# Half of the attention probabilities transposed by VectorE blocks and a DMA over DRAM in place of TensorE

### What is the reference?

```python
x = x + L0_xattn(layernorm(x), ctx)      # (4, 256, 256)
x = x + L0_ffn(layernorm(x))             # 1024 wide, 2:4 sparse
x = x + L1_xattn(layernorm(x), ctx)
x = x + L1_ffn(layernorm(x))             # 8 merged experts, 96 wide

# L1_xattn, 16 heads, ctx of 256 rows x 64
scores = einsum('bhsr,bhlr->bhsl', q_r, k_r)
attn = softmax(scores, axis=-1)
ctx_c = einsum('bhsl,bld->bhsd', attn, kv_rope)
ctx_lat = einsum('bhsd,hkd->bshk', ctx_c, w_kc_kv)
out = ctx_lat.reshape(b, s, H * K) @ Wo.T
```

### What does the change do?

The two units of a context step go two ways. The odd unit is transposed by TensorE as before, eight transposes. The even unit's exponentials are written in blocks of 32 columns (buffer `P0` as query-column block q, key half t, head h, 32); VectorE transposes all 32x32 blocks of the buffer in one instruction; SyncE stores the result to a DRAM area, one unit of 512 KB, and loads it back in four pieces that regroup the blocks across partitions into `PT`. `PT` has three buffers in place of two. The context copy moves from VectorE to ScalarE. The orders of all engines are arranged anew, the loads at the start and the expert loads between the stores and loads of the probabilities included.

```diff
+            def spill(w):
+                sp.wait_ge(t_out, w + 1)
+                sp.dma_start(spill_area[w], Tb[w % 2][:].rearrange("p q t h s -> p q (t h s)")).then_inc(spilled[w % 2], 16)
+
+            def fetch(w):
+                sp.wait_ge(spilled[w % 2], 16 * (w // 2 + 1))
+                if w == 2:
+                    sp.wait_ge(ffn_D, NB)
+                if w >= 3:
+                    sp.wait_ge(pv_ready, w - 2)
+                for q in range(4):
+                    sp.dma_start(PT[w % 3][32 * q:32 * q + 32, 0].rearrange("p b t h s -> p b (t h s)"),
+                                 spill_area[w][:, q].rearrange("(b p) e -> p b e", b=4)).then_inc(ld_pt[w % 3], 16)
...
+            def pt_high(w):
+                act.wait_ge(pt_ready, 2 * w + 2)
+                if w >= 3:
+                    act.wait_ge(pv_ready, w - 2)
+                act.activation(PT[w % 3][:, 1, :, 1].rearrange("p b h s -> p h b s"),
+                               bank[:, 5, :].rearrange("p (h b s) -> p h b s", h=4, b=4), ACT.Copy).then_inc(pt_out1, 1)
...
             def exponential(u):
                 act.wait_ge(sc_max, u + 1)
                 if u >= 2:
-                    act.wait_ge(pt_ready, 2 * u - 2)
+                    act.wait_ge(*((pt_ready, u - 1) if u % 2 else (t_out, u // 2)))
                 for h in range(4):
-                    last = act.activation(Pb[u % 2][:, h, :], bank[:, 2 * (u % 2) + h // 2, (h % 2) * S:(h % 2 + 1) * S],
-                                          ACT.Exp, bias=negmax[:, u % 4, h:h + 1], accum_out=rowsum[:, u % 4, h:h + 1])
+                    at = bank[:, 2 * (u % 2) + h // 2, (h % 2) * S:(h % 2 + 1) * S]
+                    if u % 2 == 0:
+                        at = at.rearrange("p (t q s) -> p q t s", t=2, q=4)
+                    last = act.activation(Pb[1][:, h, :] if u % 2 else Pb[0][:, :, :, h, :], at, ACT.Exp, bias=negmax[:, u % 4, h:h + 1], accum_out=rowsum[:, u % 4, h:h + 1])
...
+            def block_transpose(w):
+                dve.wait_ge(p_norm, 2 * w + 1)
+                if w == 0:
+                    dve.wait_ge(ffn_D, NB - 1)
+                if w >= 2:
+                    dve.wait_ge(spilled[w % 2], 16 * (w // 2))
+                dve.transpose(Tb[w % 2][:].rearrange("p q t h s -> p (q t h s)"),
+                              Pb[0][:].rearrange("p q t h s -> p (q t h s)")).then_inc(t_out, 1)
...
-            def probs_transpose(u):
-                pe.wait_ge(p_norm, u + 1)
+            def probs_transpose(w):
+                pe.wait_ge(p_norm, 2 * w + 2)
...
             def context(w):
                 b = w // 4
-                pe.wait_ge(pt_out0, 2 * w + 2)
-                pe.wait_ge(pt_out1, 2 * w + 2)
+                pe.wait_ge(ld_pt[w % 3], 64 * (w // 3 + 1))
+                pe.wait_ge(pt_out0, w + 1)
+                pe.wait_ge(pt_out1, w + 1)
...
                             last = pe.matmul(bank[64 * j:64 * j + 64, 6, c * S:(c + 1) * S], KVN[:, 2 * b + lt, :],
-                                             PT[w % 2][:, lt, 2 * j + c, :], start=(lt == 0), stop=(lt == 1))
+                                             PT[w % 3][:, :, :, lt, 2 * j + c, :].rearrange("p i b s -> p (i b) s"), start=(lt == 0), stop=(lt == 1))
```

The last attention steps of TensorE's order, before and after:

```diff
-            scores(30)
-            probs_transpose(27)
-            attn_out(2, 1)
-            probs_transpose(28)
-            context(13)
-            scores(31)
-            probs_transpose(29)
-            moe_gate(0)
-            probs_transpose(30)
-            context(14)
-            probs_transpose(31)
-            moe_gate(1)
-            context(15)
+            scores(30)
+            context(12)
+            scores(31)
+            attn_out(2, 1)
+            probs_transpose(14)
+            moe_gate(0)
+            context(13)
+            moe_gate(1)
+            probs_transpose(15)
+            context(14)
+            moe_up(0)
+            context(15)
```

More of the change, by code:

```diff
@@ L192, in two_layers @@
         ld_wgu = [sem(f"ld_wgu{j}") for j in range(4)]
+        spilled = [sem(f"spilled{i}") for i in range(2)]
+        ld_pt = [sem(f"ld_pt{i}") for i in range(3)]
+        spill_area = nc.dram_tensor("spill_area", (UNITS // 2, P, 4, S), F32).ap()
         stored = sem("stored")
@@ L345, in _, with router_load, expert_load @@
             expert = [sp.value_load(dom[0:1, g:g + 1], min_val=0, max_val=NE - 1) for g in range(NG)]
[L347 to L350, removed]
+            def router_load():
+                sp.wait_ge(x_done, 8)
+                for t in range(2):
+                    sp.dma_start(stageM[:, t, 0:NE], ins["gwT"][:, t, :]).then_inc(ld_moe, 16)
+            def expert_load(g):
                 for s in range(2):
@@ L354, in _, with down_load @@
                                  ins["gup"][bass.ds(expert[g], 1), s].rearrange("a p t c -> p (a t) c")).then_inc(ld_moe, 16)
-            for g in range(NG):
+            def down_load(g):
                 done = 0
@@ L362, in _ @@
                     done += k
+            def spill(w):
[10 more added lines that the diff above has]
+                                 spill_area[w][:, q].rearrange("(b p) e -> p b e", b=4)).then_inc(ld_pt[w % 3], 16)
+            spill(0)
+            fetch(0)
+            spill(1)
+            router_load()
+            expert_load(0)
+            fetch(1)
+            expert_load(1)
+            spill(2)
+            expert_load(2)
+            fetch(2)
+            spill(3)
+            down_load(0)
+            fetch(3)
+            spill(4)
+            fetch(4)
+            spill(5)
+            expert_load(3)
+            spill(6)
+            fetch(5)
+            down_load(1)
+            expert_load(4)
+            expert_load(5)
+            fetch(6)
+            spill(7)
+            down_load(2)
+            expert_load(6)
+            expert_load(7)
+            fetch(7)
+            spill(8)
+            fetch(8)
+            down_load(3)
+            spill(9)
+            fetch(9)
+            spill(10)
+            down_load(4)
+            fetch(10)
+            spill(11)
+            fetch(11)
+            spill(12)
+            fetch(12)
+            down_load(5)
+            spill(13)
+            spill(14)
+            down_load(6)
+            down_load(7)
+            fetch(13)
+            fetch(14)
+            spill(15)
+            fetch(15)
             for t in range(NB * TT):
@@ L478, in _ @@
             scale(12)
+            rope(2, 3)
+            rope(3, 0)
             scale(13)
@@ L488, in _ @@
             scale(19)
+            rope(3, 2)
             rope(3, 3)
@@ L708, in _ @@
             magnitude(1, 0)
-            magnitude(1, 1)
[L710 to L715, removed]
+            fold_out("T3")
+            fold_out("G5")
+            sim_softmax(3)
+            silu(2, 0)
+            silu(2, 1)
+            ln_high(6)
+            magnitude(1, 1)
+            fold_out("M3")
             magnitude(2, 0)
-            ln_high(6)
             magnitude(2, 1)
@@ L719, in _ @@
             silu(3, 0)
-            fold_out("M3")
+            ln_normalise(7)
+            silu(3, 1)
             magnitude(3, 0)
+            fold_out("N5")
+            fold_out("G6")
+            silu(4, 0)
             fold_out("T4")
-            silu(3, 1)
-            fold_out("N5")
+            fold_out("M4")
+            silu(4, 1)
+            ln_high(7)
             magnitude(3, 1)
[L726 to L729, removed]
@@ L757, in _ @@
             q_high(0, 1)
             magnitude(7, 0)
+            magnitude(7, 1)
+            exponential(0)
             q_high(0, 2)
[L760 to L763, removed]
             exponential(1)
             exponential(2)
+            ln_high(9)
+            q_high(0, 3)
+            exponential(3)
+            pt_high(0)
             q_high(1, 0)
-            pt_high(0)
-            pt_high(1)
-            exponential(3)
@@ L770, in _ @@
             exponential(4)
-            pt_high(2)
-            pt_high(3)
-            ln_high(10)
             exponential(5)
             q_high(1, 1)
+            context_out(0)
             exponential(6)
-            pt_high(4)
+            pt_high(1)
             q_high(1, 2)
-            pt_high(5)
+            ln_high(10)
             exponential(7)
+            pt_high(2)
             q_high(1, 3)
             exponential(8)
-            pt_high(6)
+            context_out(1)
+            exponential(9)
@@ new lines, in _ @@
+            context_out(2)
+            pt_high(3)
+            exponential(10)
+            ln_high(11)
+            exponential(11)
+            context_out(3)
+            q_high(2, 0)
+            pt_high(4)
+            exponential(12)
+            context_out(4)
+            exponential(13)
+            exponential(14)
+            q_high(2, 1)
+            pt_high(5)
+            exponential(15)
+            q_high(2, 2)
+            pt_high(6)
+            exponential(16)
```

(210 more changed lines are left out.)

602 lines of the change are left out of this document (256 added, 346 removed).

### What does the profiler show before the change?

One profiled execution on the slowest core, in us unless ns is written; L12 is line 12 of the kernel. 1 busy time (PEld: TensorE's weight loads), 2 busy tenths in 40 slices (PEclk: granted clock), 3 DMA queues, 4 the chain that ended last, 5 costly groups with the idle time before them and its releaser, 6 DMA issues.

```text
span 326.1 us, 6881 instructions
## 1 busy us (share of the span) xinstructions
PE 317.9 (97%) x2472; PEld 281.5 (86%) x2472; DVE 239.5 (73%) x578; ACT 186.0 (57%) x491; POOL 109.1 (33%) x230
## 2 busy tenths in 40 slices
PE   8978999999999999999999999999999999999995
PEld 8766898899899988878888888787888889999995
DVE  3888869949594799587665775687877558968873
ACT  2588994323433255677766487467876603667640
POOL 1353402003100716758754455466346300100000
PEclk9979999999999999999999999999999999999999
DMA  7999691000002000045200000000000000001010
GB/s 161 299 299 285 215 359 76 2 0 2 2 0 77 5 3 0 2 103 130 67 0 3 0 2 3 0 3 0 3 2 0 0 2 0 8 12 34 16 34 32
DMA packets 14960, 18.29 MB, mean 56 GB/s; under 512 B 5837, under 2 KB 11406, under 8 KB 14799
## 3 DMA queue, kind: packets, MB, share of 16 engines
q1 hardware_dynamic: 14926, 17.85, 18.7%
HBM read 16.80 MB, written 1.05 MB: 55 GB/s over the span
## 4 chain that ended last, share of the span: by engine, by line
PE 96%; DVE 1%; ACT 1%; issue 1%; POOL 0%; POOLq 0%; DVEq 0%; ACTq 0%
PE bank L1446 33%; PE bank L1650 9%; PE bank L1669 9%; PE bank L1600 9%; PE bank L1679 9%; PE bank L1637 8%; PE bank L1732 4%; PE bank L1455 3%; PE bank L1470 2%; PE bank L1560 2%; PE bank L1735 2%; PE bank L1719 2%; PE bank L1537 1%; PE bank L1523 1%; PE bank L1504 1%; PE bank L1548 1%
## 5 line engine op out<-in xcount | busy, mean ns | idle before, releaser
L433 POOL TENSOR_SCALAR P<-P,rowrcp 128x256 f32<-128x256 f32 x128 | 61.6, 502 | 46.8 <-DVE rowrcp L1075 46.2
L620 ACT ACTIVATE P<-bank,negmax 128x256 f32<-128x256 f32 x128 | 59.1, 481 | 20.3 <-PE bank L1650 14.6
L1079 DVE TENSOR_REDUCE negmax<-bank 128x4 f32<-128x1024 f32 x32 | 38.7, 1217 | 3.7 <-PE bank L1637 3.3
L1446 PE MATMUL bank<-XH,WH 128*128 128x256 f32 x128 | 38.4, 300 | 0.0
L1446 PE MATMUL bank<-XL,WH 128*128 128x256 f32 x128 | 36.2, 282 | 0.0
L1446 PE MATMUL bank<-XH,WL 128*128 128x256 f32 x128 | 36.1, 282 | 0.0
L1650 PE MATMUL bank<-ident,P 128*128 128x128 f32 x256 | 33.9, 275 | 0.0
L1650 PEld LDWEIGHTS bank<-ident,P 128*128 128x128 f32 x256 | 28.5, 140 | 3.3 <-POOL P L433 0.7
L1669 PE MATMUL bank<-PT,KVN 128*64 128x256 f32 x256 | 31.2, 385 | 0.0
L612 ACT ACTIVATE PT<-bank 128x512 f32<-128x512 f32 x32 | 19.5, 610 | 19.4 <-PE bank L1650 19.4
L1679 PE MATMUL bank<-NN,ctx 128*128 128x256 f32 x128 | 29.0, 380 | 0.0
(11 more groups left out here) (148 smaller groups left out, 780.3 us busy)
## 6 DMA issues: line engine op xcount, KB each, us to landing
stage<-in_wgu SPq DMA_DIRECT2D x4, 512.0 KB, 12.5
wq<-in_wq SPq DMA_DIRECT2D x4, 512.0 KB, 9.0
woT<-in_woT SPq DMA_DIRECT2D x4, 512.0 KB, 6.8
kcqT<-in_kcqT SPq DMA_DIRECT2D x4, 384.0 KB, 9.7
stageM<-in_gup SPq DMA_DIRECT2D x16, 96.0 KB, 2.4
X<-in_x SPq DMA_DIRECT2D x4, 256.0 KB, 5.4
wd<-in_wd SPq DMA_DIRECT2D x1, 1024.0 KB, 7.9
out_x<-X SPq DMA_DIRECT2D x8, 128.0 KB, 1.7
```

The source lines that it names most:

```text
L433: last = pool.tensor_scalar(Pb[u % 2][:, h, :], Pb[u % 2][:, h, :], rowrcp[:, u % 4, h:h + 1], 1.0, ALU.mult, ALU.mult)
L620: last = act.activation(Pb[u % 2][:, h, :], bank[:, 2 * (u % 2) + h // 2, (h % 2) * S:(h % 2 + 1) * S], ACT.Exp, bias=negmax[:, u % 4, h:h ...
L1079: dve.tensor_reduce(negmax[:, u % 4, :], bank[:, 2 * (u % 2):2 * (u % 2) + 2, :].rearrange("p a (h s) -> p (a h) s", h=2), AX.X, ALU.max, ...
L1446: last = pe.matmul(dst, a, m, start=(n == 0), stop=(n == 3 * len(pairs) - 1))
```

### What were the times without the change?

| what | value |
| --- | --- |
| median of 3 runs | 328.42 us |
| profiled execution, its own time | 327.99 us |
| its span | 326.1 us |
| TensorE matmul busy | 317.9 us, 97% |
| VectorE busy | 239.5 us, 73% |
| ScalarE busy | 186.0 us, 57% |
| GpSimd busy | 109.1 us, 33% |
| VectorE eviction of transposed probabilities (L1070) | 32 x 678 ns |
| ScalarE eviction of transposed probabilities (L612) | 32 x 610 ns |
| VectorE copy of a context (L1094) | 16 x 692 ns |
| granted TensorE clock, whole run | 0.995 of full |

### Faster or slower?

The edit saved 2.6% of the run time.

The changed kernel takes 319.7 us (median of 4 runs, 318.23 to 320.92), against 328.18 us for the kernel before in the same rounds: a ratio of 0.9738, 95% interval 0.9698 to 0.9779. It is 8.5 us faster. The forecast was 316 us with a range of 311.5 to 322.5.

The account below looks back on a forecast made before the run. TensorE was taken to set the time, with 96% of the chain that ended last: 328.4 - 15.1 (transposes removed) + 2.7 (2 us waits, 0.7 us start) = 316.0 us, range 311.5 to 322.5 us.

Parts of the forecast that it names:

- this step: TensorE in the attention: sixteen of thirty-two probability transposes leave the chain, 16 x 0.945 = 15.1 us saved.
- The path over DRAM: Even unit's probabilities, 512 KB: block transpose 1.2 us, store 3 us, four-piece load 5 us.
- The path as a whole: Even unit from scores to context: 15.5 us, against 25 us between most scores and contexts, 20 us for the last.
- VectorE didn't get busier: VectorE gets sixteen block transposes at 1.2 us, loses sixteen evictions and all context copies, so gets no busier.
- The context matmuls kept their pace: TensorE's context matmuls stay at their present pace although they now read runs of 32 columns.
- The step that failed: Added cost of the change: 2 us for waits and 0.7 us for the start, 2.7 us in the sum.
- waits in the attention: Allowance of 2 us for waits at the last contexts, which are close, and in the queues.
- the rearranged start: Start of the kernel in its new order: an allowance of 0.7 us lost.
- The feared loop: Even probability buffer: exponential, reciprocal, scaling and block transpose take 6.3 us of a pair's 7.5 us, in ordered queues.
- The slow case: Every pair 1.3 us late through the even buffer's loop: 21 us lost, 334 us; chance of a slower kernel 0.08.
- The pairs' pace: Attention stage: one pair of units every 7.5 us.

### Why was the prediction right in direction and range, and 3.7 us too low?

**The main cause.** The attention stage is bound by TensorE, and the change takes sixteen of thirty-two transpose groups off its list. In the kernel before, TensorE did not wait once between the first scores and the last context. The change took 15.2 us of transposes out of that stretch (30.1 to 14.9 us), and the kernel became 8.5 us faster (328.2 to 319.7 us); 6.1 us were given back, as told below. Doing each of the remaining sixteen groups twice added 13.5 us of transposes and made the changed kernel 12.3 us slower (332.0 against 319.7 us), so they count nearly one for one. The prediction had this step, with 16 x 0.945 = 15.1 us by the chain of waits. The step held.

**The path over DRAM is hidden.** The prediction put the store at 3 us, the four-piece load at 5 us and the block transpose at 1.2 us. By the trace the store took 2.9 us (median), each piece 2.9 us with the four issued within 1.3 to 2.6 us, and the block transpose 1.24 us. No wait of TensorE names a DMA. Leaving the whole route out brought 1.9 us by the medians (317.8 us) and 0.8 us by the trace's attention stretch. The path as a whole was longer than forecast, though. From a pair's first scores to the landing of its last piece the prediction had 15.5 us; the trace has 15.2 to 24.7 us, partly because some loads stand in SyncE's queue behind a later store or the expert loads. It stayed hidden because the contexts start 19.5 to 27.9 us behind their scores; the shortest lead of a landing over its context was 1.5 us. The Trainium skill, page "DMA: Bandwidth & Descriptors", section "Anatomy of one DMA — SWDGE (gpsimd) path", gives a DMA a fixed part of about 2.0 us besides its bytes; it speaks of transfers that GpSimd issues. Here SyncE issued them. The shortest landing on this route was 2.4 us, which agrees, but the eight output stores of the kernel before, 128 KB each and also from SyncE, landed in 1.7 us (median), less than the fixed part alone; for these the measurement decides.

**VectorE didn't get busier.** As forecast: 239.5 us before and after. The Trainium skill, page "VectorE: DVE Perf Modes", section "The three transpose paths", says that VectorE transposes 32x32 blocks only and never a full 128x128 tile. The kernel bears this out: the blocks need the regrouping over DRAM, and the trace prices the VectorE part at 1241 ns for 1,024 float32 columns.

**The context matmuls kept their pace.** The prediction assumed it: 385 ns mean for 256 matmul records in both traces, though the operand now lies in runs of 32 columns.

**The step that failed is the price of the new order.** The prediction allowed 2 us for waits in the attention and 0.7 us for the rearranged start, 2.7 us together, and let all of TensorE's other steps keep their pace. The traces show 6.1 us. TensorE's waits in the attention are 1.7 us, so that allowance held. The start lost 1.7 us and not 0.7. Two terms are missing in the sum: 2.3 us in the attention, where the same scores, projections, query steps and expert products hold TensorE longer because they stand in more and shorter groups and more often right behind scores; and 0.4 us behind the attention. The price of the changed sequence, 4.4 us with the start, was put at 0.7 us.

**The waits are small only because the other engines' orders changed too.** In the kernel before TensorE waited for nobody in the attention, but the other engines were only just ahead of it. Leaving half of the transposes out of the kernel before, with no route in their place, brought 6.7 us and not 15 (321.3 us). TensorE then waited 5.5 us: 1.8 for VectorE's additions of the projections, 1.5 for exponentials, 1.2 for scaled rows and 1.0 for the residuals that VectorE makes of split operands. The changed kernel with its route left out leaves out the same work in the new orders; it took 317.8 us, with 1.5 us of waits.

**The start was a loss that couldn't be had back alone.** With the old orders up to the attention the first scores came 1.6 us earlier, counted in work, and the kernel took 321.7 us, no less than with the new start, the attention stretch being 2.5 us longer. With three quarters of GpSimd's scaling also left out it took 318.7 us and the stretch was 2.9 us shorter again. So the scaling was a large part of what ate the lead. The waits for exponentials stayed (1.7 us); the waits that went are those for scaled rows and for VectorE's residuals of layer norm and queries. Putting back the old order of the loads alone gave 320.9 us, no gain.

**The feared loop didn't come.** The slow case had the even buffer's loop 1.3 us late per pair, 334 us in all. VectorE's transposes waited 8.4 us in all for scaled rows, but ScalarE's exponentials waited for a block transpose only once, for 1.0 us, and TensorE for exponentials only once, for 0.2 us. The pairs' pace, 119.2 us from the first to the last scores or 7.5 us a pair, was as forecast.

**What stays open.** Why a group takes 0.15 to 0.2 us longer right behind scores is not shown by any run, nor was an order tried that keeps the kinds together. Which step of the new start costs the 1.7 us was not isolated; TensorE's waits before the first scores are 5.4 us against 4.7 us, which is less than half of it. With the new start the shorter scaling took only 0.9 us out of the attention stretch, so the 1.7 us of waits there come from several queues (0.5 us each for query residuals on VectorE and for the context copy on ScalarE, 0.4 us for scaled rows, 0.2 us for exponentials).

### What carries over to other kernels?

When one engine holds 96% of the chain, work taken off it counts one for one only up to the slack of the others. Ask how far ahead of it they run: here a removal of 15 us in the old order gave 6.7 us, and the same removal with the orders arranged anew 10.2 us (328.0 to 317.8). Price the new sequence of the limiting engine too, group by group with the neighbour that each will have, from the same trace: here 2.3 us lay in that. A trip over DRAM of 512 KB cost at most 2 us in all where the order left 20 to 28 us between the scores and the context that uses them, but its landing was at times only 1.5 us ahead. In this kernel a gain in the early stage was lost again where the next stage's first long chain did not start earlier too.

### What did the runs show of the hardware?

**A group behind scores.** The scores' matmuls use 64 of TensorE's 128 rows (64*128 in the views above), the other groups here 128. A group right behind scores held TensorE longer than the same group behind transposes or other full-height groups: eight probability transposes 1.02 against 0.87 us, four layer-norm transposes 0.59 against 0.44, a query step of twelve matmuls 1.63 against 1.43, a projection of sixteen 3.65 against 3.46. The longer times also come right behind contexts, whose weights have 64 columns (128*64): transposes 1.02 us, a query step 1.64. Contexts themselves took 1.88 us behind either.

**A start with two speeds.** The start of this kernel has two speeds. In the changed kernel's trace TensorE's granted clock is down in one stretch of the start, in the trace with the shorter scaling in two. The view by windows (us; busy us of PE, PEld, DVE, ACT, POOL; granted clock; DMA share; GB/s), first the changed kernel:

```profile
16.00:24.00 8.00, 6.71 (x36) 5.40 (x37) 6.67 (x22) 4.46 (x12) 4.52 (x12) 0.79 1.04 322
24.00:32.00 8.00, 6.39 (x48) 4.84 (x47) 5.82 (x19) 7.62 (x20) 2.97 (x8) 1.00 1.07 289
```

The changed kernel with the shorter scaling:

```profile
16.00:24.00 8.00, 6.59 (x36) 5.20 (x36) 6.92 (x23) 4.46 (x12) 4.29 (x13) 0.79 1.03 358
24.00:32.00 8.00, 6.64 (x30) 5.70 (x30) 4.31 (x13) 6.27 (x16) 2.11 (x6) 0.58 1.06 283
```

A mean of 0.58 over 8 us is mostly time at 1.2 GHz instead of 2.4 GHz. TensorE had idled for 1.4 of the 8 us before it, and in the changed kernel it had idled about as long (1.3 us) and was then granted the full clock. The idle time of that stretch alone does not tell which comes: with the route left out TensorE had idled 2.6 us and was then granted 0.57, and with the old start and the shorter scaling 2.8 us and was then granted the full clock. The scores then begin at 119.0 us and not 117.0 us, 2.0 us late, with the same orders up to there. Of the five traces with the new order of TensorE's start two have it at 119.0 us and three at 117.0 to 117.5 us. The four timed runs of the changed kernel look like the same two groups: 318.2 and 318.9 us at a whole-run clock of 0.995, 320.5 and 320.9 us at 0.988 and 0.984. That is not shown, as only the first of them has a trace here, and the whole-run clock alone does not decide: the shorter scaling took 317.2 us at 0.989 in one run. Comparisons of kernels with this start are in any case uncertain by about 2 us; for these the attention stretch of the traces was the better measure.

**A strided operand cost nothing.** Context matmuls that read runs of 32 float32 columns (128 bytes) took 379 ns in the median, as with runs of 256 columns.
